# A selective-scan phase in which GpSimd takes three of sixteen output products and several small elementwise steps from VectorE

**Trace summary.** The page is one execution under the profiler, slowest core; times in us unless marked ns, Lnnn a source line. Parts: engine busy times, 40 slices in busy tenths (PEclk is TensorE's granted clock), DMA queues, the critical chain, the costliest instruction groups (busy, mean ns, idle before and its releaser), DMA issues. The chain is left out here.

```text
span 2369.6 us, 38755 instructions
## 1 busy us (share of the span) xinstructions
PE 1926.2 (81%) x12576; PEld 1053.2 (44%) x12576; DVE 1798.0 (76%) x4354; ACT 1330.3 (56%) x2865; POOL 801.5 (34%) x683
## 2 busy tenths in 40 slices
PE   6778788775688888876963758999999999999985
PEld 2233233332344444443422425666665566666553
DVE  5999999998477666641226769989896799999865
ACT  5666666662144444333434237888885488888731
POOL 4555565553102222222441243333331233333211
PEclk8999999999699999978986779999999999999997
DMA  5333332320211111103235130000000000000010
GB/s 147 92 99 94 103 94 84 104 71 14 90 33 39 32 40 34 37 21 103 87 86 173 57 116 1 9 2 2 1 2 21 7 6 6 1 1 1 2 36 27
DMA packets 102295, 117.04 MB, mean 49 GB/s; under 512 B 27780, under 2 KB 78255, under 8 KB 101104
## 3 DMA queue, kind: packets, MB, share of 16 engines
q1 hardware_dynamic: 98000, 106.51, 15.4%
q0 software_dynamic: 4096, 8.06, 1.0%
HBM read 71.44 MB, written 38.11 MB: 46 GB/s over the span
## 5 line engine op out<-in xcount | busy, mean ns | idle before, releaser
L394 POOL TENSOR_TENSOR m_bu<-m_dtu,m_brow 128x1024 f32<-128x1024 f32 x128 | 302.2, 2363 | 225.0 <-DVE m_hs L781 210.3
L781 DVE TENSOR_TENSOR_SCAN m_hs<-m_ps_da,m_bu 128x1024 f32<-128x1024 f32 x128 | 292.8, 2288 | 14.3 <-ACT m_ps_da L625 2.8
L1340 ACT ACTIVATE a_pt<-a_ps_s 128x1024 f32<-128x1024 f32 x128 | 131.0, 1024 | 253.2 <-PE a_ps_s L1118 251.0
L625 ACT ACTIVATE m_ps_da<-m_dt,m_a_neg 128x510 f32<-128x510 f32 x256 | 166.0, 680 | 188.6 <-DVE m_hs L781 187.9
L479 PE MATMUL m_ps_y_ps<-m_prod,m_ident 128*128 128x512 f32 x512 | 263.2, 639 | 0.0
L2836 ACT ACTIVATE l_pe<-l_ps_s,l_nbias,l_qs 128x192 f32<-128x192 f32 (+1 forms) x512 | 244.4, 487 | 32.6 <-DVE l_nbias L2992 32.5
L1110 PE MATMUL a_ps_s<-a_heads 32*128 32x256 f32 x1024 | 188.8, 449 | 62.6 <-DVE a_mpad L1457 30.0
L1457 DVE TENSOR_REDUCE a_mpad<-a_ps_s 128x4 f32<-128x1024 f32 x128 | 156.9, 1226 | 101.7 <-PE a_ps_s L1110 100.0
L1118 PE MATMUL a_ps_s<-a_qm,a_heads 32*128 32x256 f32 x1024 | 187.0, 442 | 2.0 <-PE a_ps_s L1118 0.9
L2608 PE MATMUL l_ps_s<-l_kT,l_qT 128*128 128x384 f32 (+1 forms) x512 | 179.9, 433 | 0.0
L2846 ACT COPY l_pT<-l_ps_t 128x256 f32<-128x256 f32 (+1 forms) x256 | 122.7, 479 | 72.6 <-PE l_ps_t L2618 45.8
(11 more groups left out here) (335 smaller groups left out, 4469.1 us busy)
## 6 DMA issues: line engine op xcount, KB each, us to landing
m_brow<-state_rows SPq DMA_DIRECT2D x64, 512.0 KB, 4.2
slots<-m_void SPq DMA_DIRECT2D x16, 516.0 KB, 5.3
e_xs<-slots SPq DMA_DIRECT2D x16, 258.0 KB
ys<-m_void SPq DMA_DIRECT2D x8, 512.0 KB, 5.5
qk<-a_qk SPq DMA_DIRECT2D x16, 256.0 KB, 2.0
a_heads<-qk SPq DMA_DIRECT2D x64, 64.0 KB
ew_w<-in_w SPq DMA_DIRECT2D x2, 2048.0 KB, 12.4
e_yy<-ys SPq DMA_DIRECT2D x16, 256.0 KB, 5.3
```

Of the source, the lines that this page charges most:

```text
L394: nc.gpsimd.tensor_tensor(bu[s % 4][:, :, :], dtu[p][:, :, :], b2, ALU.mult).then_inc(bu_rd, 1)
L625: last = nc.scalar.activation(da[s % 2][:, h, :, 1:], dt[p][:, h, :, 1:], ACT.Exp, scale=a_neg[:, h, s:s + 1])
L781: dve.tensor_tensor_scan(hs[s % 2][:, :, :].rearrange("p h t -> p (h t)"), da[s % 2][:, :, :, :].rearrange("p h q t -> p (h q t)"), bu[s % ...
```

**Old kernel.**

- time, median of 3 runs: 2375.95 us (2365.39 to 2381.04)
- the profiled execution: 2371.45 us
- its span: 2369.6 us
- VectorE busy in the span: 1798.0 us (76%)
- GpSimd busy in the span: 801.5 us (34%)
- first and last scan start: 34.6 us and 572.8 us

**Reference program.**

```python
def _L0_attn_ref(x, in_proj_w, conv_w, conv_b, x_proj_w, dt_proj_w, dt_proj_b, A_log, D_param, out_proj_w):
    xz = x @ in_proj_w
    xb, z = jnp.split(xz, 2, axis=-1)
    xb = jax.nn.silu(_causal_depthwise_conv(xb, conv_w, conv_b))
    proj = xb @ x_proj_w
    dt = jax.nn.softplus(proj[..., :DT_RANK] @ dt_proj_w + dt_proj_b)
    b = proj[..., DT_RANK:DT_RANK + D_STATE]
    c = proj[..., DT_RANK + D_STATE:]
    a = -jnp.exp(A_log)
    def step(state, ts):
        u_t, dt_t, b_t, c_t = ts
        da = jnp.exp(dt_t[:, :, None] * a)
        dbu = dt_t[:, :, None] * b_t[:, None, :] * u_t[:, :, None]
        state = da * state + dbu
        return (state, jnp.einsum('bds,bs->bd', state, c_t))
    _, ys = lax.scan(step, state0, (to_t(xb), to_t(dt), to_t(b), to_t(c)))
    y = (jnp.swapaxes(ys, 0, 1) + D_param * xb) * jax.nn.silu(z)
    return y @ out_proj_w

x = L0_attn_x
x = x + _layernorm(_L0_attn_ref(_layernorm(x, axis=-1), ...), axis=-1)
x = x + _layernorm(_L0_ffn_ref(_layernorm(x, axis=-1), ...), axis=-1)    # attention and 8 experts
x = x + _layernorm(_L1_attn_ref(_layernorm(x, axis=-1), ...), axis=-1)   # window attention
x = x + _layernorm(_L1_ffn_ref(_layernorm(x, axis=-1), ...), axis=-1)    # local attention, two layers
```

**Patch.** GpSimd makes the product with C for the states 2, 6 and 9 of each group, from rows of C that three more DMAs per group spread over the partitions; TensorE adds them from a buffer of their own and spreads only 13 rows. GpSimd also makes the two subtractions of the split (the second now on 96 partitions instead of 32), `dt*u` (but for group 0) and the residual sum (but for group 7). The scan writes to four buffers instead of two. The input statistics of all groups are made before the loop. The two halves of `y_ps` become one tile, gated by one instruction, and several pieces for group g+1 move to other states of the loop.

```diff
+    BY_POOL = (2, 6, 9)
+    BY_DVE = tuple(s for s in range(NS) if s not in BY_POOL)
+    ND, NK = len(BY_DVE), len(BY_POOL)
...
-        hs = [m.sb(f"hs{i}", [P, H, GT]) for i in range(2)]
+        hs = [m.sb(f"hs{i}", [P, H, GT]) for i in range(4)]
+        crow = [m.sb(f"crow{i}", [P, GT]) for i in range(2)]
+        prodk = m.sb("prodk", [P, H, GT])
...
# sync
+                def spread_c(g, s):
+                    j = NK * g + BY_POOL.index(s)
+                    at_least(sp, prodk_rd, j - 1)
+                    sp.dma_start(crow[j % 2][:, :],
+                                 rows_dram[g % 2][NS + s:NS + s + 1, :].partition_broadcast(P)).then_inc(crow_in[j % 2], 16)
...
# gpsimd
+                def times_c(g, s):
+                    n, j = g * NS + s, NK * g + BY_POOL.index(s)
+                    pool.wait_ge(crow_in[j % 2], 16 * (j // 2 + 1))
+                    pool.wait_ge(scanned, n + 1)
+                    at_least(pool, yk_acc, j)
+                    c2 = crow[j % 2][:, :].unsqueeze(1).to_broadcast([P, H, GT])
+                    nc.gpsimd.tensor_tensor(prodk[:, :, :], hs[s % 4][:, :, :], c2, ALU.mult).then_inc(prodk_rd, 1)
+                def split(g, p):
+                    pool.wait_ge(bc_hi, g + 1)
+                    nc.gpsimd.tensor_tensor(rest[:, :], raw[0:96, :], bc[p][:, :], ALU.subtract).then_inc(rest_rd, 1)
+                def split_low(g):
+                    pool.wait_ge(mid_rd, g + 1)
+                    at_least(pool, bc_rd, g)
+                    nc.gpsimd.tensor_tensor(rest2[:, :], rest[:, :], mid[:, :], ALU.subtract).then_inc(rest2_rd, 1)
+                def step_input(g, p):
+                    pool.wait_ge(dt_rd, 2 * g + 2)
+                    pool.wait_ge(u_sb, 2 * g + 2)
+                    nc.gpsimd.tensor_tensor(dtu[p][:, :, :], dt[p][:, :, :, :].rearrange("p h q t -> p h (q t)"),
+                                            u[p][:, :, :], ALU.mult).then_inc(dtu_rd, 1)
+                def post_add(g):
+                    pool.wait_ge(on_act, g + 1)
+                    nc.gpsimd.tensor_tensor(xo[g], on[:, :, :], xt[:, g, :, :], ALU.add).then_inc(on_rd, 1)
                 def body(g, p):
+                    q, last = 1 - p, g + 1 == NG
                     for s in range(NS):
                         drive(g, p, s)
+                        if s >= 4 and s - 4 in BY_POOL:
+                            times_c(g, s - 4)
                         if g > 1 and s == 4:
                             post_rstd(g - 2)
-                        if g + 2 < NG and s == 14:
-                            pre_rstd(g + 2)
+                        if g > 1 and s == 8:
+                            post_add(g - 2)
+                        if not last:
+                            if s == 12:
+                                split(g + 1, q)
+                            if s == 14:
+                                split_low(g + 1)
+                            if s == 15:
+                                step_input(g + 1, q)
...
# tensor
+                def add_pool_state(g, s):
+                    pe.wait_ge(prodk_rd, NK * g + BY_POOL.index(s) + 1)
+                    for h in range(H):
+                        last = pe.matmul(y_ps[:, h, :], ident[:, :], prodk[:, h, :], start=False, stop=False)
+                    last.then_inc(yk_acc, 1)
                 def body(g, p):
-                    for s in range(NS):
-                        if s + 1 < NS:
-                            c_row(g, p, s + 1)
-                        add_state(g, s)
+                    for i, s in enumerate(BY_DVE):
+                        pe.wait_ge(prod_rd, ND * g + i + 1)
+                        if i + 1 < ND:
+                            c_row(g, p, BY_DVE[i + 1])
                         (pieces for group g+1 at fixed states)
+                        add_state(g, s)
+                        for k in BY_POOL:
+                            if s == min(d for d in BY_DVE if d > k + 1):
+                                add_pool_state(g, k)
...
# vector
-                    at_least(dve, prod_rd, n - 1)
-                    dve.tensor_tensor_scan(hs[s % 2]...
+                    if n >= 4 and (n - 4) % NS in BY_POOL:
+                        dve.wait_ge(prodk_rd, NK * ((n - 4) // NS) + BY_POOL.index((n - 4) % NS) + 1)
+                    elif n >= 4:
+                        dve.wait_ge(prod_rd, ND * ((n - 4) // NS) + BY_DVE.index((n - 4) % NS) + 1)
+                    dve.tensor_tensor_scan(hs[s % 4]...
                 def body(g, p):
                         scan(g, p, s)
                         if s == 1 and g > 0:
                             gate(g - 1, 1 - p)
-                        if s > 0:
+                        if s > 0 and s - 1 in BY_DVE:
                             times_c(g, s - 1)
-                        if s == 5 and g > 1:
-                            post_add(g - 2)
-                            if s == 8:
-                                split(g + 1, 1 - p)
-                            if s == 9 and g + 2 < NG:
-                                pre_stats(g + 2, p, 8 * (g + 2 - p) + 16)
-                            if s == 11:
+                            if s == 12:
                                 step_size(g + 1, 1 - p)
-                            if s == 13:
-                                split_low(g + 1)
...
+                pre_stats(0, 1)
                 weights()
+                pre_stats(1, 2)
+                pre_stats(2, NG)
                 step_size(0, 0)
+                step_input(0, 0)
```

**Estimate beforehand.** The prediction took VectorE to bound the first phase; 78.7 us of work leaving it, plus 5, minus 7 for waits, gave 77 us less: 2299 us, range 2278 to 2326 us, with the rest of the kernel unchanged.

**After the run.** The kernel now needs 2.9% less time.

The changed kernel takes 2308.31 us (median of 10 runs, 2303.24 to 2312.27) beside 2379.16 us before (10 runs): a ratio of 0.9705, with a 95% interval of 0.9688 to 0.9722. That is 71 us less; 77 us less were forecast. The profiled execution of the changed kernel took 2304.05 us, its span is 2302.3 us.

A forecast was written before the change was run, and what follows sets the result against it.

The forecast's parts named there:

- the sum: First phase: 78.7 us of priced work leaving VectorE, plus 5, minus 7 for waits, or 77 us less.
- VectorE bounds the phase, so what leaves it counts: First phase: VectorE busy 58.48 of 60 us, so work leaving it shortens the phase if the other engines keep up.
- the pieces that it priced: On VectorE: 24 products, both split subtractions, seven dt*u and six residual sums leave, 78.7 us by their durations.
- 5 us more without a row: Added to the 78.7 us; input statistics of six groups leaving the loop were called some microseconds more, not priced from rows.
- GpSimd keeps pace at about 87%: First phase: GpSimd's work grows from 302 to about 400 us in some 460 us, so it should mostly keep pace.
- the way to the other side: Slow GpSimd pieces, 302 + 200 us busy, hold up scans at group boundaries: about 2405 us; slower by over 1%: 0.03.
- TensorE's load, forecast near 90%: First phase: TensorE's load stays nearly the same in a shorter phase, near 90%.
- About 7 us for waits of the in-order queues: First phase: about 7 us taken off the gain for waits that the in-order queues now cause.
- 24 products, 28.7 us: First phase: 24 products of 1.196 us each leave VectorE for GpSimd, counted as 28.7 us.

**Why the prediction was right, with two terms that were not.**

The main cause of the 71 us is the small work that left VectorE, the engine that set the pace of the first phase: with both subtractions of the split, dt*u and the residual sum put back on it, the changed kernel took 38 us more (by the ratios to the kernel before; the first phase took 37.7 us more by the trace). The second cause is one that the sum left out, the four scan buffers: alone in the kernel before they took 17 us off, and with the wait for the product just ahead put back, as two buffers need it, the changed kernel was 9 us slower. The products that GpSimd took over gave nothing as the kernel stands: with all 16 on VectorE the changed kernel took 2308.55 us beside 2308.31 us (0.9683 and 0.9705 of the kernel before, with overlapping intervals). The other 16 to 24 us of the 71 were not tried apart; the largest candidate is the input statistics, which took about 9 us of VectorE in the loop before and now run ahead of it.

Point by point:

- *VectorE bounds the phase, so what leaves it counts.* Right. In the loop over the states VectorE's busy time fell from 525.15 to 437.22 us, by 87.9 us; the forecast had 78.7 us for the pieces that it priced, and 5 us more without a row, which stand for the input statistics. Two pieces were miscounted, which nearly evens out: seven residual sums lie in the loop, not six (13.7 us), and seven of the eight of each subtraction (27.0 us, not 29.7 us). The input statistics were about 9 us, not 5 us.
- *GpSimd keeps pace at about 87%.* Right: it is busy for 405.81 of 472.20 us, 86%, and the only wait of VectorE for it is 2.5 us ahead of the first scan. The prediction named as the way to the other side that GpSimd's new pieces run at half the speed of its old product. Only the second subtraction did (2.05 us; 1.15 us for the first). The 2405 us given for that case do not follow from its own sum: 502 us of GpSimd work are less than the 543 us of the loop before. TensorE's load, forecast near 90%, was 384.42 of 472.20 us, 81%.
- *About 7 us for waits of the in-order queues.* This is the step that failed in size: the waits of VectorE for other engines in the loop rose from 4 to 34 us. Most of them begin at one place. TensorE's program now has the second half of the next group's convolution ahead of adding the state's product; it needs the bank that ScalarE's first silu empties, and that silu stands one state later in ScalarE's program. TensorE stood still for it for 15.3 us in all, and the rows of C, the second silu and the decays behind it came late. With that silu one state earlier the kernel took 2288.16 us, 20 us less than the changed kernel (24 us by the ratios), and VectorE's waits for rows of C and decays fell from 30.9 to 12.1 us. (The norm of an older group moved behind the silu with it; the wait stood also in the two groups without such a norm.) A profile of the kernel before could not show this wait: TensorE waited there for no silu. Reading both programs side by side could: whose turn comes first, the matmul that needs the bank or the activation that frees it.
- *Four scan buffers.* The sum had nothing for them. Two buffers made each scan wait for the product issued just ahead of it on the same engine, and the profile of the kernel before showed it only as a rhythm: 3.53 us from scan to scan beside 2.29 + 1.20 us of work, with no wait named. With four buffers it is 3.32 us. Over some 90 such pairs that is about 19 us: some 12 us of the idle time that no wait names, which fell from 14 to 1 us, and for the rest instructions that now overlap a little (0.07 us each).
- *24 products, 28.7 us.* The instructions left VectorE, the phase got no shorter by it. With all products back on VectorE, where they take 27 us, the waits for rows of C and decays are 11.6 instead of 30.9 us, and the seven sums for dt (the step sizes, made on VectorE) take 8.5 instead of 17.2 us, since GpSimd is then idle beside them; 19.3 + 8.7 us make up for the 27 us. That is no law of this offload: with the silu a state earlier, GpSimd's products are worth 12 us by the trace and 14 us by the ratios.

The sum of the loop as measured is 87.9 us less work, 29 us more waits and 12 to 13 us less unnamed idle time, together 71 us less; forecast were 83.7 us less work and 7 us more waits. So 22 us too little for waits and about 17 us that the sum did not have (13 of gaps, 4 of work) nearly cancelled. That the time landed 9 us from the forecast is in part luck.

**What to carry to other kernels.**

When work leaves the engine that sets the pace, each step of that engine gets shorter, and every producer that had slack must be checked again in program order: one in-order wait between two helpers (here a matmul waiting for the activation that frees its bank) ate as much here as the offload of the products freed, and moving one activation a step earlier gave back 20 us. A wait on the instruction just ahead on the same engine cost 0.21 us on every round here without showing up as a wait; more buffers removed it. And an offload is best tested by taking it back alone: of three moves in this change one gave 38 us, one 9 to 17 us and one nothing until the silu was moved.

**What the runs showed of the hardware.**

- A VectorE instruction with both inputs in SBUF and a GpSimd instruction held each other up in these traces; a VectorE instruction that reads PSUM was not drawn out. The sum for dt (128 x 1024) took 2.45 us on average in the changed kernel, with GpSimd at work all the while, and 1.22 us with all products back on VectorE, where GpSimd was idle meanwhile; the residual sum took 1.95 us in the loop before and 0.69 us after it, when GpSimd was idle. The product with C in PSUM took 1.20 us in every kernel, with GpSimd busy for 58% of the loop or for 86%. It also goes the other way: GpSimd's second subtraction took 2.14 us next to VectorE's sum for dt, and 1.16 us without GpSimd's products, when the two no longer met. Where a clear case can be read, the instruction that started later was the one drawn out. In the changed kernel a sum for dt that started at 255.93 us, 1.02 us behind a `bu` of GpSimd (the product that makes the scan's input), took 2.41 us. With the small pieces back on VectorE one started 0.06 us ahead of a `bu`, took 1.21 us, and two `bu` took 6.65 us together instead of 4.7 us (rows below). The Trainium skill, "SBUF — State Buffer", section "Who interferes with whom", says that a VectorE `tensor_tensor` with both inputs in SBUF contends with GpSimd's reads, and that issue order decides who blocks; these numbers agree.

```profile
141.85 1.21 DVE L807 TENSOR_TENSOR m_dt<-m_above,m_lnp 128x1024 f32<-128x1024 f32 x1
141.91 6.65 POOL L410 TENSOR_TENSOR m_bu<-m_dtu,m_brow 128x1024 f32<-128x1024 f32 x2
```

- GpSimd took 2.36 us for a product of 1024 columns that VectorE does in 1.20 us, and 2.35 us for dt*u, which took VectorE 1.22 us in the kernel before. The Trainium skill, "GPSIMD Engine Reference", section "4.1 Engine selection", calls GpSimd about twice as slow for two-input operations; this trace agrees.
- TensorE's granted clock fell after some of the times that it had stood still. Stretches of the changed kernel (length; busy time of PE, PEld, DVE, ACT and POOL; then the clock, DMA share and GB/s):

```profile
222.00:226.90 4.90, 4.85 (x12) 1.79 (x10) 4.90 (x4) 3.83 (x8) 4.90 (x3) 1.00 0.01 4
226.90:229.20 2.30, 0.00 (x0) 0.00 (x0) 2.30 (x2) 2.25 (x4) 2.30 (x2) 1.00 0.82 157
229.20:232.20 3.00, 2.92 (x5) 1.19 (x6) 2.64 (x2) 2.97 (x4) 3.00 (x3) 0.62 0.97 344
232.20:234.40 2.20, 2.20 (x5) 0.94 (x4) 0.00 (x0) 0.84 (x1) 2.20 (x2) 0.74 1.02 404
234.40:240.00 5.60, 5.60 (x15) 2.51 (x14) 3.47 (x3) 3.27 (x4) 1.89 (x1) 1.00 0.42 154
```

After 2.3 us without a matmul the clock is 0.62 and 0.74 in the next two stretches, that is, part of them at 1.2 instead of 2.4 GHz: the convolution's four matmuls took 3.10 us instead of 1.88 to 1.90 us. So this 2.4 us wait cost TensorE another 1.2 us in the matmuls right behind it. It did not do so each time: of the five groups with a wait of 2.42 us at this place, the matmuls behind it took 2.72 to 3.52 us in three (clock 0.54 to 0.70), and 1.96 us at a clock of 1.00 in the other two.
